# Four-layer graph network on 8 cores: converting DMAs, early layer-0 products, no jump, and a bias by matmul

## The chip, the cores and the metric

The kernel runs on all 8 cores of one Trainium2 chip. Each core computes two of the 16 graphs and talks to no other. The metric is the device time in microseconds of the slowest core, the median over runs. Names of engines: PE is TensorE, DVE is VectorE, ACT is ScalarE, POOL is GpSimd, SP is SyncE, which here only issues DMAs.

## The reference

`x` is (16, 1024, 256) and `adj` is (16, 1024, 1024), 0 or 1 with one element in 64 set. There are four layers, each followed by `x = layernorm(x + layer(x, adj))`.

```
layers 0 and 2 (gated):
  norm = (sum(|adj|, -1) + 1e-6) ** -0.5          # layer 2: sum(adj)
  f_hom = (adj @ ((x @ theta) * norm)) * norm
  gate  = sigmoid(x @ W_t + b_t)
  out   = elu(gate * f_hom + (1 - gate) * (x @ W_h))
layer 1 (chain):
  curr = x @ W.T; out = w[0] * curr
  3 times: curr = (adj / (adj.sum(2) + 1e-9)) @ curr; out += w[k] * curr
  out = leaky_relu(out + conv_b)
layer 3:  out = adj @ (x @ weight) + bias
```

## The kernel before, in words

**Tiles and precision.** A graph has T = 8 tiles of 128 nodes, taken in pairs `u` for much of the element work. A core's two graphs are slots 0 and 1, and `ORDER` gives eight steps (layer 0 slot 0, layer 0 slot 1, layer 1 slot 0, and so on), of `place` 0 to 7. PE multiplies in the fp32r format, rounded from fp32. To keep fp32's precision, each factor is held as a high part (rounded) and a low part (the remainder): `xt_hi`, `xt_lo`, `w_hi`, `w_lo`, `f_hi`, `f_lo`. `adj` is 0 or 1 and needs no low part, but PE asks for its copy in the fp32r format.

**A step.** `turn` transposes x by PE into `turn_ps`; ACT's `turned` (L572) takes the high part and DVE's (L817) the low one. `through_weights(step, t)` (L462, L476) multiplies tile t by theta and W_h together (6 matmuls 512 wide) and, in gated layers, by W_t (6 matmuls 256 wide) into one of two logit banks. ACT then copies `side` (L703) and `f_hi` scaled by the norm (L677), DVE makes `f_lo` (L832). In gated layers DVE adds the gate's bias, the same row in every partition, to the logits (`logits`, L825, into `gate`), and ACT takes the tanh of that in place (L638) one round later: `tanh(step, t - 1)` stands behind `high_part(step, t)`. PE's logits of tile t wait until DVE has read those of tile t - 2. Then `product` (L524) computes adj @ f in blocks (m, t): m is the source tile, t the output tile. The first three output tiles are begun together (`BEGUN_TOGETHER`), m on the outside; t = 3 to 7 follow one after the other, with the next step's transposes between them. DVE reads the result (`read_last`, L873), POOL mixes it by the gate (`mix`, L1025 and L1028), ACT takes relu and exp (L643, L645), DVE adds the residual and finds statistics (L898 to L921), POOL turns these into the deviation (`inverse_deviation`, L1035 to L1041), ACT normalises x (L652).

**Loading the adjacency.** The kernel gets `adj` twice, by rows and transposed, as 8 tiles of 128 x 1024 fp32 (512 KB) each, a graph. SP moves all 32 tiles (`PASSED`) through five staging buffers `stage_adj` (L367): 8 row tiles of slot 0, 8 transposed ones, then the same of slot 1. The buffer's next transfer waits for its readers. Row tiles are read by ACT (`degrees`, L583, row sums) and DVE (`mask`, L778 and L784, which ors the sign and low bits of all elements). `LOOKS` says in which round each is looked at; slot 1's first three lie in step 0's product. Transposed tiles are copied into `adj`, which converts them to fp32r: 14 by DVE (L767, places in `COPIES`), two by ACT (L591).

**The flag.** The masks tell whether all elements of `adj` are sure to be 0 or 1 or the like. ACT sums the mask (`mark`, L597), PE adds it over the partitions (`add_marks`, L427, behind round 6 of the weights), DVE makes `odd_graph` (`find_flag`, L791 and L795), and PE reads it into a register (`read_flag`) ahead of the product. `If_eq` takes the fp32r product; `Else` takes a general one in plain fp32. Behind the first product both paths join, so that the taken path jumps over the `Else` body. ACT reads the flag too (`end_sums`). With these inputs the flag is 0.

**The norms.** POOL's `find_norms(step, u)` (L999, L1002) needs two row sums. ACT's `high_part` waits for it at even t. POOL's order between the two layer-0 steps is: mix(0, 0), mix(0, 1), inverse_deviation(0, 0), mix(0, 2), inverse_deviation(0, 1), find_norms(1, 0), mix(0, 3). All engines work their queues in order, and the order is written out by hand.

Of the kernel before, what the change touches and what calls it, by code (L numbers as in the profile page):

```python
# [19 lines left out]
P = 128  # L20
# [36 lines left out]
COPIES = ({5: [0], 6: [1], 7: [2], 8: [3, 4, 5, 6, 7]}, {3: [0], 4: [1], 5: [2], 6: [3], 8: [4, 5]})  # L57

ACT_COPIES = ([], [6, 7])


MARK_BEFORE = (6, 5)
MARKS_AFTER = (6, 6)
# [9 lines left out]
         {(0, True, 3): [0], (0, True, 4): [1], (0, True, 6): [2], (1, False, 0): [3], (1, False, 1): [4],  # L73
# [50 lines left out]
def gnn_stack(nc, x, adj_rows, adj_t, weights, small, out):  # L124
# [9 lines left out]
    with ExitStack() as ctx:  # L134
# [36 lines left out]
        ones = sb("ones", [P, 2], F32R)  # L171
        minus_half = sb("minus_half", [P, T])
# [38 lines left out]
        reload_pass = [sem(f"reload_pass{s}") for s in range(SLOTS)]  # L211
        reload_adj = [sem(f"reload_adj{s}") for s in range(SLOTS)]
# [4 lines left out]
        ones_set = sem("ones_set")  # L217
        half_set = sem("half_set")
# [19 lines left out]
        pe_marks = signal("pe_marks", start)  # L238

# [15 lines left out]
        dve_logit = signal("dve_logit", gated(T))  # L255
# [20 lines left out]

        by_dve = [sum(tiles.values(), []) for tiles in COPIES]
        dve_copied = [sem(f"dve_copied{s}") for s in range(SLOTS)]
        act_copied = [sem(f"act_copied{s}") for s in range(SLOTS)]


        def copied(s, m):
            if m in ACT_COPIES[s]:
                return act_copied[s], ACT_COPIES[s].index(m) + 1
            return dve_copied[s], by_dve[s].index(m) + 1
# [22 lines left out]

        def y_buffer(step, u):
            return y[:, (step.place * PAIRS + u) % Y_BUFFERS]  # L310
# [9 lines left out]
        PASSED = [(s, whole, m) for s in range(SLOTS) for whole in (adj_rows, adj_t) for m in range(T)]  # L320


        def stage_of(s, whole, m):
            n = PASSED.index((s, whole, m))
            return n % STAGES, n // STAGES + 1
# [19 lines left out]
        def _(sp):  # L345
# [10 lines left out]
            def stage_free(s, whole, m):  # L356
                if whole is adj_rows:
                    sp.wait_ge(dve_masked.sem, dve_masked.at(STEPS[s], m + 1))
                    sp.wait_ge(act_degree.sem, act_degree.at(STEPS[s], m + 1))
                else:  # L360
                    sp.wait_ge(*copied(s, m))
                sp.sem_inc(waits_apart, 1)

            for n, (s, whole, m) in enumerate(PASSED):
                if n >= STAGES:
                    stage_free(*PASSED[n - STAGES])
                sp.dma_start(stage_adj[:, n % STAGES, :], whole[s, m]).then_inc(staged[n % STAGES], 16)  # L367
                if n == 2 * T - 1:
                    load_half_x(1, 0)
                if n == 2 * T + 1:  # L370
                    load_half_x(1, 1)
                if n == 2 * T + 3:
                    sp.dma_start(second_weight, weights[:, FIRST]).then_inc(load_second, 16)
# [25 lines left out]
        def _(pe):  # L399
# [37 lines left out]
            def through_weights(step, t):  # L437
# [28 lines left out]
                if step.gated:  # L466
# [4 lines left out]
                    if t >= 2:  # L471
                        pe.wait_ge(dve_logit.sem, dve_logit.at(step, t - 1))
                    elif t == 1 and step.before():
                        pe.wait_ge(dve_last.sem, dve_last.at(step.before(), T))
                    for n, (x_part, w_part, k) in enumerate(parts):
                        last = nc.tensor.matmul(logit_bank(step, t), x_part[:, k, tile], w_part[:, k, first + 2, :],  # L476
                                                start=n == 0, stop=n == len(parts) - 1)
# [3 lines left out]
            def bank_free(step, stage, t):  # L481
# [5 lines left out]
                if stage == 0 and t == 2:  # L487
                    if step.gated:
                        pe.wait_ge(dve_logit.sem, dve_logit.at(step, T))
# [674 lines left out]
```

## Time and profile before

| | us |
|---|---|
| median of 3 runs (338.99 to 340.03) | 340.02 |
| the profiled execution, whole | 340.34 |
| its span on the slowest core (core 5) | 338.2 |
| spans of the eight cores | 333.0 to 338.2 |
| PE busy | 303.7 |
| DVE busy | 231.2 |
| ACT busy | 155.3 |
| POOL busy | 149.4 |

The core read 21.37 MB, nearly all in the first 93 us, all issued by SP. All times in the rows below are microseconds from the span's start on core 5. Matmuls are pipelined, so one's duration overlaps the next; the distance between starts tells the pace. The granted clock is the share of TensorE's full 2.4 GHz that was granted in a stretch; the level below is 1.2 GHz.

### The profile page before, as it was taken

To read this page: it belongs to the slowest core of one execution; us is meant where nothing else is said; L and a number is where in the kernel's file an instruction comes from. 1 tells how busy PE (TensorE), PEld (TensorE's weight loads), DVE (VectorE), ACT (ScalarE), POOL (GpSimd) and SP (SyncE) were. 2 spreads that over 40 slices of the span, in tenths; PEclk is the share of its full clock that TensorE was granted. 3 is DMA by queue.
4 is the path that set the end of the run, shared out by engine and by line. 5 is a ranking of instruction groups with operands and counts; after the bars stand their busy time and mean duration, and the time that the engine had idled before them with its cause. 6 is when DMAs were issued, how large, how long until landed. Compare 5 with 4: busy or idle time off the path is not lost.

```text
span 338.2 us, 6088 instructions; the slowest of 8 cores (333.0 to 338.2 us)
## 1 busy us (share of the span) xinstructions
PE 303.7 (90%) x2244; PEld 287.4 (85%) x2244; DVE 231.2 (68%) x483; ACT 155.3 (46%) x337; POOL 149.4 (44%) x236
## 2 busy tenths in 40 slices
PE   2787898879895999999999999999999999799992
PEld 1676797757885999999999999989998999799991
DVE  0679479887899777438874445784598649977452
ACT  2678136686475344202533211375266626533622
POOL 0115057783587840001881000533656365984732
PEclk9999879999999799999999999999999999999998
DMA  6987996347500000000000000000000000000131
GB/s 189 309 292 195 278 323 236 123 145 245 210 0 2 2 0 2 0 2 2 1 2 0 2 0 2 0 4 0 2 0 3 0 2 0 1 2 2 43 144 68
DMA packets 6947, 23.93 MB, mean 71 GB/s; under 512 B 768, under 2 KB 1152, under 8 KB 6656
## 3 DMA queue, kind: packets, MB, share of 16 engines
q1 hardware_dynamic: 6912, 23.47, 21.8%
q8 instruction: 22, 0.36, 0.4%
q14 instruction: 13, 0.11, 0.1%
HBM read 21.37 MB, written 2.10 MB: 69 GB/s over the span
## 4 chain that ended last, share of the span: by engine, by line
PE 49%; DVE 23%; DMA 9%; POOL 7%; issue 5%; ACT 4%; SPq 1%; DVEq 0%; POOLq 0%; ACTq 0%
PE product_ps L524 36%; PE x_ps L462 5%; DMA stage_adj<-in_adj_t 5%; DVE y L902 5%; DMA stage_adj<-in_adj_rows 4%; DVE y L898 3%; DVE abs_adj L778 3%; PE product_ps L462 2%; DVE f_lo L832 2%; PE turn_ps L419 2%; PE product_ps L476 2%; POOL mixed L1028 2%; DVE xt_lo L817 2%; PE logit_ps L476 2%; DVE stats L916 1%
## 5 line engine op out<-in xcount | busy, mean ns | idle before, releaser
L524 PE MATMUL product_ps<-f_hi,adj 128*128 128x256 f32 x768 | 191.4, 289 | 5.0 <-DVE adj L767 2.3
L524 PE MATMUL product_ps<-f_lo,adj 128*128 128x256 f32 x768 | 187.8, 284 | 0.0
L524 PEld LDWEIGHTS product_ps<-f_hi,adj 128*128 128x128 f32 x768 | 148.7, 194 | 7.0 <-issue 4.5
L524 PEld LDWEIGHTS product_ps<-f_lo,adj 128*128 128x128 f32 x768 | 148.8, 194 | 0.0
L1035 POOL TENSOR_SCALAR rstd<-mean_var 128x2 f32<-128x2 f32 x32 | 8.8, 276 | 119.0 <-DVE mean_var L921 118.5
L652 ACT ACTIVATE x<-y,shift,rstd 128x256 f32<-128x256 f32 x63 | 34.2, 594 | 27.7 <-POOL shift L1041 27.7
L572 ACT ACTIVATE xt_hi<-turn_ps 128x512 fp32r<-128x512 f32 x32 | 18.9, 596 | 59.0 <-PE turn_ps L419 59.0
L832 DVE SCALAR_TENSOR_TENSOR f_lo<-product_ps,norms,f_hi 128x256 fp32r<-128x256 f32 x40 | 19.2, 479 | 27.4 <-ACT f_hi L738 25.7
L462 PE MATMUL x_ps<-w_hi,xt_hi 128*128 128x512 f32 (+1 forms) x80 | 29.6, 370 | 4.0 <-DVE w_lo L927 1.9
L817 DVE TENSOR_TENSOR xt_lo<-turn_ps,xt_hi 128x512 fp32r<-128x512 f32 x32 | 21.8, 684 | 13.7 <-ACT xt_hi L572 13.7
L738 ACT ACTIVATE f_hi<-product_ps,norms 128x256 fp32r<-128x256 f32 x32 | 14.5, 471 | 35.7 <-PE product_ps L524 35.7
L846 DVE SCALAR_TENSOR_TENSOR side<-product_ps,norms,side 128x256 f32<-128x256 f32 x48 | 22.6, 474 | 9.7 <-PE product_ps L524 9.7
L462 PE MATMUL x_ps<-w_lo,xt_hi 128*128 128x512 f32 (+1 forms) x80 | 29.2, 364 | 0.0
L462 PE MATMUL x_ps<-w_hi,xt_lo 128*128 128x512 f32 (+1 forms) x80 | 28.8, 360 | 0.0
L1025 POOL TENSOR_TENSOR mixed<-mixed,gate 128x512 f32<-128x512 f32 x16 | 21.1, 1318 | 15.4 <-DVE mixed L873 15.4
L419 PE MATMUL turn_ps<-identity,x 128*128 128x128 f32 x128 | 19.8, 283 | 8.2 <-DMA x<-in_x 6.7
L1028 POOL TENSOR_TENSOR mixed<-mixed,side 128x512 f32<-128x512 f32 x16 | 24.8, 1549 | 1.3
L1039 POOL TENSOR_TENSOR rstd<-rstd,minus_half 128x2 f32<-128x2 f32 x32 | 23.1, 723 | 2.7
L873 DVE SCALAR_TENSOR_TENSOR mixed<-product_ps,norms,side 128x256 f32<-128x256 f32 x32 | 14.7, 473 | 12.5 <-PE product_ps L524 12.3
L583 ACT ACTIVATE f_hi<-stage_adj 128x1024 fp32r<-128x1024 f32 x16 | 17.0, 1064 | 12.6 <-DMA stage_adj<-in_adj_rows 12.6
L419 PEld LDWEIGHTS turn_ps<-identity,x 128*128 128x128 f32 x128 | 15.3, 146 | 8.5 <-issue 7.5
L902 DVE SCALAR_TENSOR_TENSOR y<-expo,y 128x512 f32<-128x512 f32 x16 | 21.8, 1363 | 0.5
(93 smaller groups left out, 529.6 us busy)
## 6 DMA issues: line engine op xcount, KB each, us to landing
stage_adj<-in_adj_rows SPq DMA_DIRECT2D x16, 512.0 KB, 9.4
stage_adj<-in_adj_t SPq DMA_DIRECT2D x16, 512.0 KB, 5.4
x<-in_x SPq DMA_DIRECT2D x4, 512.0 KB, 10.6
stage_adj<-in_weights SPq DMA_DIRECT2D x1, 1024.0 KB, 5.1
out<-x SPq DMA_DIRECT2D x1, 1024.0 KB, 4.1
out<-x SPq DMA_DIRECT2D x3, 256.0 KB, 2.5
gate<-in_weights SPq DMA_DIRECT2D x1, 512.0 KB, 6.6
constants<-in_small SPq DMA_DIRECT2D x1, 258.5 KB, 7.7
```

Of the source, the lines that this page charges most:

```text
L419: last = nc.tensor.transpose(turn_ps[u % 2][:, k, t * P:(t + 1) * P], xs[s][:, 2 * u + t, k * P:(k + 1) * P], identity[:, :])
L462: last = nc.tensor.matmul(x_bank(step, t)[:, 0:width * D], x_part[:, k, tile], w_part[:, k, first:first + width, :], start=n == 0, stop=n ...
L524: last = nc.tensor.matmul(product_bank(step, stage, t), block, f, start=(m == 0 and part is f_hi), stop=(m == T - 1 and part is f_lo))
L572: nc.scalar.activation(xt_hi[:, :, 2 * u * P:(2 * u + 2) * P], turn_ps[u % 2][:, :, :], ACT.Copy).then_inc(act_xt_hi.sem, 1)
L652: last = nc.scalar.activation(xs[step.slot][:, t, :], y_buffer(step, u)[:, t % 2, :], ACT.Identity, scale=rstd[:, t:t + 1], bias=shift[:, ...
L817: nc.vector.tensor_tensor(xt_lo[:, :, at], turn_ps[u % 2][:, :, :], xt_hi[:, :, at].bitcast(F32), ALU.subtract).then_inc(dve_xt.sem, 1)
L832: nc.vector.scalar_tensor_tensor(f_lo[:, b, t, :], source, scale, f_hi[:, b, t, :].bitcast(F32), ALU.mult, ALU.subtract).then_inc(dve_f.se ...
L846: nc.vector.scalar_tensor_tensor(side[:, t, :], source, norms[:, s, CONV + stage + 1, t:t + 1], side[:, t, :], ALU.mult, ALU.add).then_inc ...
L902: nc.vector.scalar_tensor_tensor(to, expo[:, u % 2], -1.0, to, ALU.add, ALU.add).then_inc(dve_y.sem, 1)
L1025: nc.gpsimd.tensor_tensor(mixed[:, u % 2], mixed[:, u % 2], pair(gate, u), ALU.mult).then_inc(pool_mul.sem, 1)
L1028: nc.gpsimd.tensor_tensor(mixed[:, u % 2], mixed[:, u % 2], pair(side, u), ALU.add).then_inc(pool_mix.sem, 1)
L1039: nc.gpsimd.tensor_tensor(at, at, minus_half[:, 0:2], ALU.pow).then_inc(pool_rstd.sem, 1)
```

## The change

**Transposed tiles.** They no longer pass through `stage_adj`. POOL issues a DMA for each, straight from `adj_t` into `adj`, from fp32 to fp32r, with a semaphore `adj_loaded` of its own. Slot 0's tiles 0 to 2 are issued behind find_norms(0, 0), tiles 3 to 7 behind find_norms(0, 1); slot 1's tiles 0 to 3 behind mix(0, 1) and 4 to 7 behind mix(0, 2), once slot 1's x has landed. The copies of DVE and ACT are gone. SP passes only 16 row tiles; it issues slot 1's x and one matrix when slot 0's transposed tile 4 has landed, and slot 1's rows when tile 6 has. Slot 1's first three row tiles are looked at in rounds 5, 6 and 7 of product 0 in place of 3, 4 and 6.

**Products in front of the flag.** In layer 0 PE computes the blocks m = 0 to 6 of the first three output tiles before it reads the flag, and the rest (`begun=True`) behind it. `add_marks` moves into this part, ahead of m = 3 (slot 0) or m = 1 (slot 1), and `find_flag` behind DVE's last weight round. ACT's mark comes at round 7 and 6, in place of 6 and 5. If the flag is set, PE gives the begun sums up.

**No jump.** Everything behind the first product is now inside the taken branch, with the second `If` nested in it.

**The bias.** In layer 0 a seventh matmul adds the bias to the logits: `chosen` has ones in rows 0 and 64 and zeros elsewhere, `bias_parts` holds the rounded bias in rows 0 to 63 and its remainder in 64 to 127. ACT's tanh reads the logits from PSUM, and PE's logits of tile t now wait for the tanh of tile t - 2. Layer 2 is as before.

```diff
             for n, (s, m) in enumerate(PASSED):
                 if n >= STAGES:
                     stage_free(*PASSED[n - STAGES])
+                sp.dma_start(stage_adj[:, n % STAGES, :], adj_rows[s, m]).then_inc(staged[n % STAGES], 16)
                 if n == 1:
                     load_half_x(0, 1)
+                if n == T - 1:
+                    adj_there(X_BEHIND)
+                    load_half_x(1, 0)
+                    load_half_x(1, 1)
+                    sp.dma_start(second_weight, weights[:, FIRST]).then_inc(load_second, 16)
+                    adj_there(ROWS_BEHIND)
...
+        def logit_read(step, t):
+            counted = act_gate if step.layer == 0 else dve_logit
+            return counted.sem, counted.at(step, t + 1)
...
                     if t >= 2:
-                        pe.wait_ge(dve_logit.sem, dve_logit.at(step, t - 1))
+                        pe.wait_ge(*logit_read(step, t - 2))
...
+                    if step.layer == 0:
+                        if step.place == 0 and t == 0:
+                            pe.wait_ge(bias_split, 2)
+                        last = nc.tensor.matmul(logit_bank(step, t), chosen[:, :], bias_parts[:, :],
+                                                start=False, stop=True)
                     last.then_inc(pe_logit.sem, 1)
...
-            def product(step, stage, general):
+            def product(step, stage, general, begun=None):
...
+                ahead = (T - 1) * together
+                if begun is not None:
+                    blocks = blocks[ahead:] if begun else blocks[:ahead]
...
+                    if begun is False and (m, t) == (MARKS_ROUND[step.slot], 0):
+                        add_marks(step)
...
-                            pe.wait_ge(*copied(step.slot, m))
+                            pe.wait_ge(adj_loaded[step.slot][m], 16)
...
                 if step.layer == 0:
+                    product(step, 0, False, begun=False)
                     read_flag(step)
...
             before_products(STEPS[0])
             with pe.If_eq(odd[0], 0):
-                product(STEPS[0], 0, False)
+                product(STEPS[0], 0, False, begun=True)
+                before_products(STEPS[1])
+                with pe.If_eq(odd[1], 0):
+                    from_second_product(False)
+                with pe.Else():
+                    from_second_product(True)
             with pe.Else():
+                give_up_begun(STEPS[0])
                 product(STEPS[0], 0, True)
-            before_products(STEPS[1])
...
             def tanh(step, t):
+                if step.layer == 0:
+                    act.wait_ge(pe_logit.sem, pe_logit.at(step, t + 1))
+                    nc.scalar.activation(gate[:, t, :], logit_bank(step, t), ACT.Tanh,
+                                         scale=0.5).then_inc(act_gate.sem, 1)
+                    return
...
+            def load_adj(s, m):
+                pool.dma_start(adj[s][:, m, :], adj_t[s, m]).then_inc(adj_loaded[s][m], 16)
+
+            def load_second(n):
+                if not SECOND_LOADS[n]:
+                    return
+                pool.wait_ge(load_x[1][1], 16)
+                pool.sem_inc(waits_apart, 1)
+                for m in SECOND_LOADS[n]:
+                    load_adj(1, m)
```

## Rows read from the trace of the kernel before

**Rows 1.** The page's chain of waits: shares by engine.

```profile
PE 49%; DVE 23%; DMA 9%; POOL 7%; issue 5%; ACT 4%; SPq 1%; DVEq 0%; POOLq 0%; ACTq 0%
```

**Rows 2.** Windows: stretch; length; busy (x) of PE, PEld, DVE, ACT, POOL; PEclk; DMA; GB/s.

```profile
24.00:36.00 12.00, 9.78 (x48) 7.93 (x47) 10.25 (x18) 9.95 (x26) 5.08 (x7) 0.86 0.76 209
...
36.00:43.00 7.00, 4.71 (x37) 4.30 (x36) 3.83 (x6) 0.63 (x2) 0.82 (x1) 0.99 0.94 301
...
62.00:82.00 20.00, 17.24 (x92) 13.32 (x91) 17.00 (x30) 15.66 (x40) 14.68 (x18) 1.00 0.57 170
...
130.00:160.00 30.00, 30.00 (x254) 30.00 (x253) 18.09 (x39) 7.50 (x16) 1.35 (x4) 1.00 0.01 2
```

**Rows 3.** Timeline of PE to 46 us: start, duration; idle before in brackets.

```profile
19.32 0.28 PE L476 MATMUL logit_ps<-w_hi,xt_hi 128*128 128x256 f32 x1
...
20.28 0.40 PE L462 MATMUL x_ps<-w_lo,xt_hi 128*128 128x512 f32 x1
...
32.10 0.19 PE L427 MATMUL turn_ps<-marks,ones 128*1 128x1 f32 x2 [1.82 <-ACT abs_adj L597]
...
33.39 0.63 PE L462 MATMUL x_ps<-w_hi,xt_hi 128*128 128x512 f32 x1
...
35.95 0.30 PE L524 MATMUL product_ps<-f_hi,adj 128*128 128x256 f32 x1
...
43.05 0.55 PE L524 MATMUL product_ps<-f_hi,adj 128*128 128x256 f32 x1 [2.31 <-DVE adj L767]
```

**Rows 4.** Timeline of ACT (ScalarE).

```profile
22.51 0.43 ACT L638 ACTIVATE gate<-gate 128x256 f32<-128x256 f32 x1
...
65.63 0.47 ACT L677 ACTIVATE f_hi<-x_ps,norms 128x256 fp32r<-128x256 f32 x1 [3.11 <-POOL norms L1002]
...
67.66 0.42 ACT L638 ACTIVATE gate<-gate 128x256 f32<-128x256 f32 x1
...
71.99 0.41 ACT L638 ACTIVATE gate<-gate 128x256 f32<-128x256 f32 x1
...
74.94 0.41 ACT L638 ACTIVATE gate<-gate 128x256 f32<-128x256 f32 x1
```

**Rows 5.** Timeline of DVE (VectorE).

```profile
13.29 1.23 DVE L778 SCALAR_TENSOR_TENSOR abs_adj<-stage_adj,abs_adj 128x1024 int32<-128x1024 int32 x1 [1.08 <-DMA stage_adj<-in_adj_rows]
...
45.14 1.34 DVE L873 SCALAR_TENSOR_TENSOR mixed<-product_ps,norms,side 128x256 f32<-128x256 f32 x3 [0.95 <-PE product_ps L524]
...
60.85 0.25 DVE L921 BATCH_NORM_AGGREGATE mean_var<-stats 128x2 f32<-128x6 f32 x2
...
88.54 0.88 DVE L873 SCALAR_TENSOR_TENSOR mixed<-product_ps,norms,side 128x256 f32<-128x256 f32 x2 [1.06 <-PE product_ps L524]
```

**Rows 6.** Timeline of POOL (GpSimd).

```profile
46.13 1.30 POOL L1025 TENSOR_TENSOR mixed<-mixed,gate 128x512 f32<-128x512 f32 x1 [8.07 <-DVE mixed L873]
...
54.01 0.99 POOL L1035 TENSOR_SCALAR rstd<-mean_var 128x2 f32<-128x2 f32 x1 [1.92 <-DVE mean_var L921]
...
61.29 1.00 POOL L1035 TENSOR_SCALAR rstd<-mean_var 128x2 f32<-128x2 f32 x1 [1.93 <-DVE mean_var L921]
...
64.89 0.71 POOL L1002 TENSOR_TENSOR norms<-norms,minus_half 128x2 f32<-128x2 f32 x1
```

**Rows 7.** Timeline of PE from 60 us.

```profile
60.12 0.47 PE L462 MATMUL x_ps<-w_hi,xt_hi 128*128 128x512 f32 x1 [1.58 <-issue]
...
65.83 0.28 PE L476 MATMUL logit_ps<-w_hi,xt_hi 128*128 128x256 f32 x1
...
81.71 0.35 PE L524 MATMUL product_ps<-f_hi,adj 128*128 128x256 f32 x1 [0.63 <-issue]
```

**Rows 8.** Groups of the first 110 us: count, busy, mean ns, idle before.

```profile
L767 DVE CAST adj<-stage_adj 128x1024 fp32r<-128x1024 f32 x14 | 10.6, 763 | 5.1 <-DMA stage_adj<-in_adj_t 5.1
...
L825 DVE TENSOR_TENSOR gate<-logit_ps,constants 128x256 f32<-128x256 f32 x8 | 3.3, 415 | 0.2 <-PE logit_ps L476 0.2
```

**Rows 9.** SP's DMA issues: start, time for all of them, count.

```profile
34.72 0.44 SPq L348 DMA_DIRECT2D x<-in_x  x1
...
37.67 1.35 SPq L367 DMA_DIRECT2D stage_adj<-in_adj_rows  x2
```

More of the change, by code:

```diff
@@ L211, in gnn_stack @@
         reload_pass = [sem(f"reload_pass{s}") for s in range(SLOTS)]
+        adj_loaded = [[sem(f"adj_loaded{s}_{m}") for m in range(T)] for s in range(SLOTS)]
         reload_adj = [sem(f"reload_adj{s}") for s in range(SLOTS)]
@@ L238, in gnn_stack @@
         pe_marks = signal("pe_marks", start)
+        pe_begun = signal("pe_begun", start)
         act_xt_hi = signal("act_xt_hi", every(PAIRS))
@@ L317, in looked_at, with stage_of @@
             return [(STEPS[s], m) for s in range(SLOTS) for m in LOOKS[s].get((step.place, in_products, t), [])]
-        PASSED = [(s, whole, m) for s in range(SLOTS) for whole in (adj_rows, adj_t) for m in range(T)]
-        def stage_of(s, whole, m):
-            n = PASSED.index((s, whole, m))
+        PASSED = [(s, m) for s in range(SLOTS) for m in range(T)]
+        def stage_of(s, m):
+            n = PASSED.index((s, m))
             return n % STAGES, n // STAGES + 1
@@ L476, in through_weights @@
                         last = nc.tensor.matmul(logit_bank(step, t), x_part[:, k, tile], w_part[:, k, first + 2, :],
[L477 removed]
+                                                start=n == 0, stop=step.layer > 0 and n == len(parts) - 1)
+                    if step.layer == 0:
[3 more added lines that the diff above has]
+                                                start=False, stop=True)
                     last.then_inc(pe_logit.sem, 1)
@@ L526, in product @@
                                                 stop=(m == T - 1 and part is f_lo))
+                    if begun is False and (m, t) == blocks[-1]:
+                        last.then_inc(pe_begun.sem, 1)
                     if m == T - 1:
@@ L542, in before_products, with give_up_begun @@
                             turn(STEPS[0], u)
-                    if step.layer == 0 and t == MARKS_AFTER[step.slot]:
-                        add_marks(step)
                 if step.layer == 0:
+                    product(step, 0, False, begun=False)
                     read_flag(step)
+            def give_up_begun(step):
+                for t in range(BEGUN_TOGETHER[step.place]):
+                    nc.tensor.matmul(product_bank(step, 0, t), xt_hi[:, 0, 0:P], xt_hi[:, 0, 0:D], start=False, stop=True)
             def from_second_product(general):
-                product(STEPS[1], 0, general)
+                if general:
+                    give_up_begun(STEPS[1])
+                product(STEPS[1], 0, general, begun=None if general else True)
                 for step in STEPS[2:]:
@@ L941, in _ @@
                         mask(*tile)
-                    if step.layer == 0:
-                        if t == MARKS_AFTER[step.slot] + 1:
-                            find_flag(step)
-                        for m in COPIES[step.slot].get(t, []):
-                            copy_tile(step, m)
-                    if step.gated:
+                    if step.gated and step.layer:
                         logits(step, t)
@@ L1086, in _ @@
                     find_norms(step, 0)
+                if step.place == 0:
+                    for m in FIRST_LOADS[0]:
+                        load_adj(0, m)
                 if before is not None and before.gated:
@@ L1097, in _ @@
                         find_norms(step, u + 1)
+                    if step.place == 0 and u == 0:
+                        for m in FIRST_LOADS[1]:
+                            load_adj(0, m)
                     if step.place == 1 and u == 0:
```

95 lines of the change are left out of this document (45 added, 50 removed).

## The prediction

> **What bounds the kernel now.** The chain of waits comes first: 49% of it lies on PE, and the rest on DVE, DMA and POOL [rows 1]. The windows say where. From 130 to 160 us PE is busy all 30.00 us with 254 matmuls, one in 0.118 us; late stretches like this are bound by PE, and the change leaves them alone. In 24 to 36 us PE is busy 9.78 of 12.00 at a granted clock of 0.86, in 36 to 43 us 4.71 of 7.00 with DMA at 301 GB/s, in 62 to 82 us 17.24 of 20.00 [rows 2]. So what the change can move is the part up to the second graph's layer-0 product. I follow four marks through it: W0, the end of the first graph's weight products (35.95 in the trace, [rows 3]); R0, VectorE's first read of product 0 (45.14, [rows 5]); N, the second graph's first norms (POOL's L1002 of 64.89 ends at 65.60, [rows 6]); R1, the first read of product 1 (88.54, [rows 5]). Behind R1 the two kernels do the same work in the same order, so R1's shift is taken as the shift of the whole.
>
> What ends last before each mark: PE waits 1.82 us for ScalarE's mark at 32.10, then 2.31 us for the copy of an adjacency tile at 43.05 [rows 3]. Between R0 and N POOL is the narrow one: 20.46 us, of which it is idle 1.92 and 1.93 us, both for VectorE's statistics [rows 6]; ScalarE then waited 3.11 us for the norms [rows 4]. From N ScalarE and PE run side by side to 81.08 (81.71 less the 0.63 us wait for the flag, [rows 7]).
>
> **Up to W0.** The mark's wait of 1.82 us goes, and with it the lower clock level behind it (1.2 GHz; the window's mean is 0.86, [rows 2]): matmuls of 0.63 us where the same ones take 0.40 [rows 3]. But logit tile t may only start when tile t-2 has been read, and in layer 0 its reader is now ScalarE's tanh, which comes one round later and behind that round's row sums. In the trace logit tile 2 starts on PE at 19.32 [rows 3], while tanh of tile 0 ends at 22.51 + 0.43 = 22.94 [rows 4]. PE so stands 3.6 us there. Behind it are one logit tile and five whole tiles. A whole tile is 6 matmuls of width 512 at two pitches of 0.118 and 7 of width 256 (the seventh is the bias): 1.42 + 0.83 = 2.25 us. 22.94 + 0.83 + 5 x 2.25 = 35.0. A wait of 1.82 us was followed by a lower clock up to 35.95, which cost 1.5 us [rows 3]; I charge the longer wait the same: W0 = 36.5, so +0.5. The bias matmuls alone are 8 x 0.118 = 0.9 us a graph, inside this. VectorE's 8 bias additions of 0.42 us a graph go [rows 8]; they lay beside PE. Its new work (three memsets, two passes over the bias, some 0.8 us by that row) comes ahead of the mask at 13.29, where it stood 1.08 us for the row tile [rows 5].
>
> **W0 to R0.** The begun part is 7 x 3 x 2 = 42 matmuls, 5.0 us. It waits at its third bank for tanh of tile 7, some 0.5 us behind the last logit. Then tile 7 and its drain, 0.5 us. VectorE finds the flag meanwhile, so I cost the flag and the marks' matmul at nothing; if PE read it only after the last begun matmul it would be the 0.63 us of [rows 7]. R0 = 36.5 + 6.0 = 42.5, against 45.14: -2.6. That holds if tile 7 has landed. The 14 copies of VectorE (0.76 us each, [rows 8]) and two on ScalarE are gone, so only bytes count: x, three matrices, one bias, 8 row tiles and 8 transposed tiles are 10.35 MB, at 301 GB/s [rows 2] 34.4 us, from about 2 us on: 36.4. The next graph's x and a matrix start behind tile 4; if all their 1.31 MB came first, 40.8. PE asks for tile 7 at about 42, so there is 1 us of cover. The row tiles share with the first three transposed ones from 17 us on; row tile 3 is needed on arrival and may be up to 1 us late, which I leave to the range.
>
> **R0 to N.** POOL's busy part is 20.46 - 3.85 = 16.6 us. It gains 8 DMA issues, in two fours between its mixes, and behind them wait its statistics, the norms, and by the norms ScalarE's f_hi. No transfer is issued by POOL in the trace. The bounds are 0.42 us (SP's issue of an x half at 0.44 [rows 9] is about this) and 1.3 us (a whole POOL pass over 512 columns, the 1.30 of [rows 6]); SP's issues of adjacency tiles are 1.35 / 2 = 0.68. I take 0.5, near SP's rows. POOL's path is 16.6 + 8 x 0.5 = 20.6 us; VectorE's statistics end at 60.85 + 0.25 = 61.10, the norms 4.5 us later; with one mask of 1.23 us [rows 5] moved behind them that path is 61.10 - 45.14 - 1.2 + 4.5 = 19.3. So N = 42.5 + 20.6 = 63.1, -2.5. POOL's other 8 issues lie at 16 to 27 us, where it is mostly idle. The jump goes: PE's 1.58 us before 60.12 [rows 7]. I give it nothing, as PE then waits for VectorE's last read and for N. At this join the Trainium skill (Runtime: NRT & Kernel Launch, Instruction fetch mechanics) says that a taken branch whose target is outside the loaded pages stalls for a fetch; the 1.58 us of "issue" agrees. By it 1.6 us would go from PE there, and by the wait behind it none from the end.
>
> **N to R1.** In the trace logit tile 2 starts at 65.83 on PE [rows 7]; on ScalarE tanh of tile 0 ends at 68.08, of tile 1 at 72.40, of tile 2 at 75.35 [rows 4]. With logits tied to tanh, tile 2 starts at N + 2.5 and is through with tile 3's weight part at N + 2.5 + 0.83 + 1.42 = 4.7, and logit tile 3 waits 2.1 us, to N + 6.8. Logit tile 4 starts at N + 9.7, and three tiles of 2.25 follow: 9.7 + 0.83 + 6.75 = N + 17.2. I add 0.3 for a clock that may fall in the 2.1 us wait: 17.5, where it was 81.08 - 65.60 = 15.5. Then 6.0 us to R1 as above, where it was 88.54 - 81.08 = 7.46: the two waits for copies go and the flag comes beside matmuls. R1 = 63.1 + 17.5 + 6.0 = 86.6, -1.9. The second graph's 16 tiles are 8.4 MB, 28 us of the 44 between R0 and R1, and the last four are issued near 60, so no transfer binds.
>
> **Sum.** +0.5 - 3.1 + 0.1 + 2.0 - 1.4 = -1.9 us. The profiled execution took 340.34 us, 2.1 beyond its span of 338.2, and would take 338.4; the median of the three runs shown is 340.02, 0.3 less, so I predict 338.1.
>
> **Rivals.**
> Costly issues on POOL: each costs 1.0 us. Then N is 42.5 + 24.6 = 67.1 and the whole +2.1: 342.1, slower. It decides from 0.5 + 1.9 / 8 = 0.74 us an issue. For it: POOL's descriptors are made by its own cores and its smallest passes run to 1.00 us when VectorE is busy [rows 6]; against it: SP's rows. With 1.3 us it is +4.5, 344.5. The Trainium skill (DMA: Bandwidth & Descriptors, SWDGE vs HWDGE vs iDMA) says that a converting DMA must come from GpSimd, whose core computes the descriptors in software, slower than the hardware path; the table at its head gives about 1 us to the first byte. No row here shows it; by that figure the estimate would be 342.1. Chance 0.27.
> Cheap issues and no clock loss: an issue of 0.34 us or less leaves VectorE's path, 19.3, and both lower-clock charges (1.5 and 0.3) fail to come: -1.9 - 1.3 - 1.8 = -5.0, 335.0. For it: the wait of 1.58 us at 60.12 left the next matmul of 512 columns at 0.47 us [rows 7]; against it: 3.6 us is longer. Chance 0.22.
> Conversion slows the transfers: at half the rate the 4.19 MB of the first graph cost 13.9 us more, tile 7 lands at 50 or later and R0 is 8 us behind my 42.5; 346 or above. For it: nothing in the trace moves with conversion; against it: as little. Chance 0.07.
> The change does nothing: the 1 us of cover, the row tile and the flag eat the 1.9 us; 340.0. Chance 0.08.
> The forecast has 0.36.
>
> **How the numbers follow.** A measurement of this kernel tells 0.3%, 1.0 us, from no change. Faster: the forecast mostly (an issue under 0.62 us), the cheap case, a little of the rest: 0.54. Same, issues of 0.62 to 0.87 us and the case of nothing: 0.18. Slower: costly issues mostly, and slow transfers: 0.28. The forecast's own range is 336.5 to 339.5. The range of all reaches from the cheap case, 334.5, to 343.5, short of 1.3 us an issue, and leaves out slow transfers.
>
> **What would show it.** PE idle about 3.6 us before logit tile 2 at 19 us and a lower clock behind; no wait for a copy at 43; R0 near 42.5; POOL's own issues with 0.5 us each between its mixes; N near 63; PE waiting for tanh at N + 4.7; no "issue" wait between product 0 and the next weights; R1 near 86.6. Wrong if R0 stays at 45 (tiles late), if POOL's issues take 0.74 us or more, or if PE doesn't wait for tanh.

## The result and the profile after

The changed kernel takes 338.5 us (median of 20 runs), the kernel before 339.67 in the same session: a ratio of 0.9971, interval 0.9959 to 0.9983, so 1.0 us (0.6 to 1.4) faster. The forecast was 338.1 us and -1.9. The profiled execution's slowest core is core 7, with a span of 336.6 us against 338.2 before.

The windows of the kernel after, to be set against [rows 2] (stretch, length, busy time and count of PE, PEld, DVE, ACT, POOL, then granted clock, DMA share, GB/s):

```profile
24.00:36.00 12.00, 11.84 (x60) 9.98 (x59) 6.79 (x9) 9.01 (x22) 4.97 (x9) 0.87 1.08 327
36.00:43.00 7.00, 6.91 (x58) 6.54 (x56) 0.81 (x3) 1.51 (x5) 0.62 (x1) 1.00 0.98 319
...
62.00:82.00 20.00, 18.52 (x91) 15.40 (x91) 10.60 (x13) 14.90 (x37) 12.83 (x14) 0.85 0.55 183
...
130.00:160.00 30.00, 30.00 (x254) 30.00 (x253) 17.94 (x42) 7.51 (x15) 1.35 (x4) 1.00 0.00 1
```

From 36 to 43 us PE is now busy throughout (4.71 of 7 before). From 62 to 82 us it is busier too, but at a granted clock of 0.85 where it had been 1.00: part of the busy time is work at the lower of its two levels, 1.2 GHz. VectorE fell from 17.00 to 10.60 us there. Late stretches are as they were.

PE's timeline after (start, duration, idle time before and what ended it), answering [rows 3] and [rows 7]:

```profile
22.71 0.39 PE L477 MATMUL logit_ps<-w_hi,xt_hi 128*128 128x256 f32 x1 [3.12 <-ACT gate L655]
...
24.86 0.63 PE L463 MATMUL x_ps<-w_hi,xt_hi 128*128 128x512 f32 x1
...
36.59 0.28 PE L482 MATMUL product_ps<-bias_parts,chosen 128*128 128x256 f32 x1
...
54.92 0.40 PE L463 MATMUL x_ps<-w_hi,xt_hi 128*128 128x512 f32 x1
...
61.95 0.58 PE L477 MATMUL product_ps<-w_hi,xt_hi 128*128 128x256 f32 x1 [3.26 <-DVE mixed L885]
...
70.41 0.38 PE L477 MATMUL product_ps<-w_hi,xt_hi 128*128 128x256 f32 x1 [0.94 <-ACT gate L655]
...
73.34 0.38 PE L477 MATMUL logit_ps<-w_hi,xt_hi 128*128 128x256 f32 x1 [0.45 <-ACT gate L655]
```

The waits for the mark and for a tile's copy are gone. In their place PE waits 3.12 us for ScalarE's tanh before logit tile 2, and runs at 0.63 us a matmul behind that wait; it waits again for tanh at 70.41 and 73.34. The first graph's weights end with the bias matmul at 36.59 + 0.28.

VectorE's and POOL's timelines after, answering [rows 5] and [rows 6]:

```profile
39.51 0.15 DVE L803 TENSOR_SCALAR odd_graph<-turn_ps 1x1 int32<-1x1 f32 x1 [2.09 <-PE turn_ps L428]
...
42.82 1.27 DVE L885 SCALAR_TENSOR_TENSOR mixed<-product_ps,norms,side 128x256 f32<-128x256 f32 x3 [3.17 <-PE product_ps L535]
...
58.02 0.25 DVE L933 BATCH_NORM_AGGREGATE mean_var<-stats 128x2 f32<-128x6 f32 x2
...
87.05 0.88 DVE L885 SCALAR_TENSOR_TENSOR mixed<-product_ps,norms,side 128x256 f32<-128x256 f32 x2 [2.06 <-PE product_ps L535]
```

```profile
49.34 2.25 POOL L1012 DMA_DIRECT2D adj<-in_adj_t  x4
...
56.49 2.25 POOL L1012 DMA_DIRECT2D adj<-in_adj_t  x4
58.81 0.65 POOL L1063 TENSOR_SCALAR rstd<-mean_var 128x2 f32<-128x2 f32 x1
...
61.96 1.65 POOL L1030 TENSOR_TENSOR norms<-norms,minus_half 128x2 f32<-128x2 f32 x1
```

R0 is 42.82, R1 87.05, and N is 61.96 + 1.65 = 63.61. An issue by POOL costs 2.25 / 4 = 0.56 us.

The page's DMA queues after (packets, MB, share of 16 engines; POOL's transfers are the software ones), then its DMA issues (count, KB each, median us to landing):

```profile
q1 hardware_dynamic: 4608, 15.08, 14.2%
q0 software_dynamic: 2304, 8.39, 7.9%
...
stage_adj<-in_adj_rows SPq DMA_DIRECT2D x16, 512.0 KB, 9.3
adj<-in_adj_t POOLq DMA_DIRECT2D x16, 512.0 KB, 9.6
```

The converting transfers take 0.94% of the DMA engines' time for each MB, as the plain ones do (7.9 / 8.39 and 14.2 / 15.08), and land about as fast as those beside them. So the rival in which conversion halves the rate is out. From 24 to 36 us 327 GB/s were moved where it had been 209.

**The marks on all cores.** Cores of one execution differ: in the kernel before, R0 lies between 40.1 and 45.1 us. The prediction's rows came from core 5, the latest. So the table gives the median of the eight cores, read from each core's timelines, for every kernel; times in us. The metric is the slowest core's time, so the latest core's R1 counts as well: 88.5 before, 87.1 after, 81.8 in e1. "W0" and "W1" are the ends of the two graphs' last weight matmuls. "Time" is the ratio to the kernel before, with its interval, and the ratio times 340.

| kernel | W0 | R0 - W0 | N - R0 | W1 - N | R1 - W1 | R1 | ratio | time |
|---|---|---|---|---|---|---|---|---|
| before | 33.7 | 8.1 | 20.8 | 15.5 | 7.4 | 86.2 | 1 | 340 |
| after | 34.2 | 5.95 | 20.8 | 17.5 | 6.0 | 84.4 | 0.9971 (0.9959 to 0.9983) | 339.0 |
| e1, bias on VectorE | 32.7 | 6.4 | 20.8 | 14.6 | 6.1 | 80.5 | 0.9826 (0.9807 to 0.9846) | 334.1 |
| e2, before with bias matmul | 35.0 | 6.7 | 20.9 | 18.2 | 5.6 | 87.2 | 1.0041 (1.0026 to 1.0056) | 341.4 |
| e4, dearer issues | 34.5 | 5.95 | 29.6 | 17.4 | 6.0 | 93.5 | 1.0223 (1.0196 to 1.0250) | 347.6 |
| e5, jump restored | 35.6 | 5.95 | 20.8 | 17.7 | 6.0 | 86.1 | 0.9966 (0.9943 to 0.9989) | 338.8 |
| e6, flag in front | 35.3 | 5.6 | 20.8 | 17.8 | 5.6 | 85.2 | 0.9963 (0.9940 to 0.9985) | 338.7 |
| e7, e1 and issues early | 32.5 | 6.7 | 26.6 | 14.6 | 6.1 | 86.9 | 0.9993 (0.9968 to 1.0018) | 339.8 |
| e8, converting DMAs alone | 34.8 | 6.0 | 20.7 | 15.6 | 5.75 | 84.0 | 0.9925 (0.9893 to 0.9956) | 337.5 |
| e9, e1 and four issues later | 32.5 | 6.5 | 20.75 | 15.4 | 6.1 | 81.2 | 0.9817 (0.9784 to 0.9851) | 333.8 |
| e10, tanh first in the round | 32.5 | 7.2 | 20.8 | 15.8 | 5.9 | 81.8 | 0.9879 (0.9850 to 0.9907) | 335.9 |
| e11, no products ahead, late mark | 32.8 | 10.4 | 20.8 | 14.6 | 9.1 | 87.2 | 1.0042 (1.0026 to 1.0058) | 341.4 |

From R1 to the end every one of these kernels needs 249.5 to 249.9 us by the same reading. Which cores are late differs from execution to execution, so the R1 of one profile and the ratio of the runs may part by 1 to 2 us, as for e5. A column's difference between kernels is steadier than R1.

### The profile page after: what moved, and what is told of

Its sections match the earlier page's. It is cut to its first block, busy times and chain, and to the rows that moved or that the text cites. A ratio compares the mean times of both kernels' runs of the same rounds, so it can differ in the third digit from the quotient of the medians.

```text
span 336.6 us, 6092 instructions; the slowest of 8 cores (332.9 to 336.6 us)
## 1 busy us (share of the span) xinstructions
PE 305.2 (91%) x2260; PEld 289.7 (86%) x2260; DVE 217.8 (65%) x458; ACT 153.1 (45%) x335; POOL 156.3 (46%) x252
## 3 DMA queue, kind: packets, MB, share of 16 engines
q1 hardware_dynamic: 4608, 15.08, 14.2%
q0 software_dynamic: 2304, 8.39, 7.9%
## 4 chain that ended last, share of the span: by engine, by line
PE 55%; DVE 17%; POOL 9%; DMA 7%; ACT 6%; issue 5%; SPq 2%; POOLq 0%; DVEq 0%; ACTq 0%
PE product_ps L535 38%; DMA stage_adj<-in_adj_rows 7%; PE x_ps L463 7%; DVE y L914 4%; PE product_ps L463 3%; DVE y L910 2%; PE logit_ps L477 2%; POOL mixed L1056 2%; PE product_ps L477 2%; PE turn_ps L420 2%; POOL mixed L1053 2%; DVE mixed L885 1%; POOL rstd L1067 1%; DVE stats L928 1%; DVE f_lo L844 1%
## 5 line engine op out<-in xcount | busy, mean ns | idle before, releaser
L535 PEld LDWEIGHTS product_ps<-f_hi,adj 128*128 128x128 f32 x768 | 147.2, 192 | 3.2 <-DVE f_lo L844 1.2
L1063 POOL TENSOR_SCALAR rstd<-mean_var 128x2 f32<-128x2 f32 x32 | 7.7, 241 | 113.2 <-DVE mean_var L933 112.6
L757 ACT ACTIVATE f_hi<-product_ps,norms 128x256 fp32r<-128x256 f32 x32 | 14.5, 472 | 35.3 <-PE product_ps L535 35.3
L829 DVE TENSOR_TENSOR xt_lo<-turn_ps,xt_hi 128x512 fp32r<-128x512 f32 x32 | 21.8, 685 | 12.0 <-ACT xt_hi L596 11.7
L1053 POOL TENSOR_TENSOR mixed<-mixed,gate 128x512 f32<-128x512 f32 x16 | 21.1, 1316 | 14.1 <-DVE mixed L885 14.1
L885 DVE SCALAR_TENSOR_TENSOR mixed<-product_ps,norms,side 128x256 f32<-128x256 f32 x32 | 14.6, 472 | 17.0 <-PE product_ps L535 17.0
L914 DVE SCALAR_TENSOR_TENSOR y<-expo,y 128x512 f32<-128x512 f32 x16 | 21.8, 1364 | 0.5
L844 DVE SCALAR_TENSOR_TENSOR f_lo<-x_ps,norms,f_hi 128x256 fp32r<-128x256 f32 x24 | 11.5, 481 | 15.4 <-ACT f_hi L698 15.2
```

The lines of the kernel that those rows point to most:

```text
L535: last = nc.tensor.matmul(product_bank(step, stage, t), block, f, start=(m == 0 and part is f_hi), stop=(m == T - 1 and part is f_lo))
L829: nc.vector.tensor_tensor(xt_lo[:, :, at], turn_ps[u % 2][:, :, :], xt_hi[:, :, at].bitcast(F32), ALU.subtract).then_inc(dve_xt.sem, 1)
L844: nc.vector.scalar_tensor_tensor(f_lo[:, b, t, :], source, scale, f_hi[:, b, t, :].bitcast(F32), ALU.mult, ALU.subtract).then_inc(dve_f.se ...
L914: nc.vector.scalar_tensor_tensor(to, expo[:, u % 2], -1.0, to, ALU.add, ALU.add).then_inc(dve_y.sem, 1)
L1053: nc.gpsimd.tensor_tensor(mixed[:, u % 2], mixed[:, u % 2], pair(gate, u), ALU.mult).then_inc(pool_mul.sem, 1)
```

## The experiments

All of them leave the computation whole. "e1" and so on are the rows of the table.

**e1: the bias back on VectorE, the rest of the change kept.**

```diff
-            counted = act_gate if step.layer == 0 else dve_logit
-            return counted.sem, counted.at(step, t + 1)
+            return dve_logit.sem, dve_logit.at(step, t + 1)
...
-                    if step.layer == 0:
-                        last = nc.tensor.matmul(logit_bank(step, t), chosen[:, :], bias_parts[:, :], ...)
...
-                    if step.gated and step.layer:
+                    if step.gated:
                         logits(step, t)
```

> The changed kernel with one part undone: in layer 0 VectorE adds the gate's bias again (16 additions of 0.42 us), PE has no seventh matmul, and PE's logits of tile t wait for VectorE's reading of tile t - 2. Theory A (the tanh as reader is what costs, +2.0 us between N and R1 and the whole of the 3.1 us wait before logit tile 2 at 19.6 us): W0 falls from 36.8 to about 33.5, R0 from 42.8 to about 39.5 (transposed tile 7 lands near 38.7 and then binds), N from 63.6 to about 60.5, N to the end of the weights from 17.2 to 15.5, R1 from 87.05 to 82.5 or so: the time 4 to 5 us under the changed kernel's 338.5, about 334. Theory B (the bias on PE pays, since VectorE is the fuller engine): VectorE's additions come back on its path, the wait for tanh is replaced by a wait for the additions, and the time is 338 to 340.

Measured: 333.57 us, 0.9826. The largest wait of PE before the product is now 0.76 us, for VectorE. The windows of e1:

```profile
24.00:36.00 12.00, 10.01 (x59) 7.93 (x58) 8.69 (x16) 9.77 (x26) 4.92 (x9) 1.00 1.07 327
36.00:43.00 7.00, 6.79 (x54) 6.25 (x54) 1.65 (x5) 0.54 (x3) 2.21 (x3) 1.00 1.01 317
62.00:82.00 20.00, 18.05 (x115) 15.25 (x113) 13.82 (x27) 14.34 (x38) 12.78 (x17) 1.00 0.48 163
```

The granted clock is 1.00 in both stretches where the kernel after has 0.87 and 0.85; VectorE has its additions back (10.60 to 13.82 us) and they delay nothing. W0 is 1.5 us earlier in the median and 3.4 on the latest core (36.87 to 33.46), and W1 - N is 2.9 shorter. The clock is not what gives the 2.9: this core and one other of e1 keep 1.00 behind PE's wait of 3.38 us (up to 59.49 here), on the other six it is 0.50 to 0.63 over the next 4 us, and W1 - N is 14.6 on all eight. Theory A stands, with about 5 us for the bias part. One detail missed: transposed tile 7 doesn't bind R0; PE goes through the begun blocks without a wait for a tile.

**e2: the bias part alone, on the kernel before.** The edit is the change's own bias part.

> The kernel before with one part of the change alone: the layer-0 bias by a matmul, tanh from PSUM, PE's logits waiting for tanh. Theory A: W0 3 us later than 35.95 (wait of about 3.5 us before logit tile 2, lower clock behind it), but the product then waits less for the copy of tile 6 at 43, so R0 only 0.5 us later; N to the end of the weights +1.7, of which the waits for copies at 86 to 88 us take back 1: R1 +1 to +1.5, the time near 341. Theory B (a relieved VectorE helps): 8 x 0.42 us fewer on VectorE in the ACT and DVE bound stretch 62 to 82 us, the time 1 to 3 us under the kernel before.

Measured: 340.81 us, 1.0041. PE's timeline of e2:

```profile
21.79 0.58 PE L484 MATMUL logit_ps<-w_hi,xt_hi 128*128 128x256 f32 x1 [3.36 <-ACT gate L653]
...
67.15 0.39 PE L484 MATMUL logit_ps<-w_hi,xt_hi 128*128 128x256 f32 x1 [1.90 <-ACT gate L653]
```

The waits are the ones forecast, but W0 moves by 1.3 us and not by 3, as PE no longer waits for the mark behind them. The part alone costs 1.4 us on the kernel before and 4.9 on the better one: there other waits (for the mark, for copies) stand behind and absorb most of it, as W0 +1.3, W1 - N +2.7 and R0 - W0 and R1 - W1 shortened by 1.4 and 1.7 show.

**e4: a dearer issue.** Behind each of POOL's issues for the second graph stands one pow and a wait for it.

```diff
                 for m in SECOND_LOADS[n]:
                     load_adj(1, m)
+                    nc.gpsimd.tensor_tensor(rstd[:, T - 2:T], norms[:, 0, ABS_NORM, 0:2], minus_half[:, 0:2],
+                                            ALU.pow).then_inc(spent, 1)
+                    pool.wait_ge(spent, m + 1)
```

> The changed kernel with one pow of 0.72 us and its semaphore, 0.8 to 0.9 us in all, behind each of POOL's 8 DMA issues for the second graph: an issue costs 1.4 us in place of 0.56. If POOL's path from R0 to N sets N, and R1's shift is the shift of the whole: N +6.2 (8 x 0.85 less 0.6 of slack), R1 and the time +6 us, 344.5. If the norms aren't what ends last, or if a shift of R1 is given back later, +2 us or less.

Measured: 346.75 us, 1.0223. POOL's timeline of e4:

```profile
50.03 0.58 POOL L1013 DMA_DIRECT2D adj<-in_adj_t  x1 [0.30 <-POOL rstd L1022]
50.63 0.73 POOL L1022 TENSOR_TENSOR rstd<-norms,minus_half 128x2 f32<-128x2 f32 x1
51.65 0.57 POOL L1013 DMA_DIRECT2D adj<-in_adj_t  x1 [0.30 <-POOL rstd L1022]
```

One issue with its pow takes 51.65 - 50.03 = 1.62 us, 1.06 more than an issue, so the eight add 8.5 and not the 6.8 that I had put in. N - R0 grew by 8.8 and R1 by about 9, the time by 8.6 by ratio. The slack of 0.6 us that I had put in isn't there. So POOL's path does decide when it is dear, a shift of R1 reaches the end whole, and the rival of costly issues named a real mechanism.

**e7: all eight issues ahead of POOL's mixes, on e1.**

```diff
-SECOND_LOADS = ([], [0, 1, 2, 3], [4, 5, 6, 7])
+SECOND_LOADS = ([0, 1, 2, 3, 4, 5, 6, 7], [], [])
...
+                if step.place == 0:
+                    load_second(0)
                 if step.gated:
                     mix(step, 0)
-                if step.place == 0:
-                    load_second(0)
```

> VectorE adds the layer-0 bias (as in the run with that part undone), and POOL issues all 8 transposed tiles of the second graph ahead of mix(0, 0), where it idles 5.6 us, in place of between its mixes. Theory A: 4 to 5 us from the bias part, and 0.5 us more because the issues leave POOL's path (VectorE's statistics then end last before the norms): about 333.5. Rival: the sum of the prediction, 8 x 0.56 = 4.5 us off a path of 20.8, of which VectorE's path of 19.3 lets 1.3 us through: 332.7. A third: 4.2 MB of transposed tiles now share the queue engines with the second graph's row tiles, which come late for rounds 5 to 7, and it is slower than the run with only the bias part undone.

Measured: 339.67 us, 0.9993: 5.7 us lost against e1, more than any of the three had. POOL's timeline of e7:

```profile
42.77 4.34 POOL L1001 DMA_DIRECT2D adj<-in_adj_t  x8 [5.35 <-DMA x<-in_x]
47.13 1.31 POOL L1042 TENSOR_TENSOR mixed<-mixed,gate 128x512 f32<-128x512 f32 x1
```

POOL stands 5.35 us at the wait for the second graph's x, which all issues keep, until 42.77; the issues then take 4.34, and mix(0, 0) starts at 47.13 where it could have at about 42. VectorE's residual, its xt_lo and PE's transposes queue behind it: N - R0 grew from 20.8 to 26.6. I had counted POOL's 5.6 idle us as free and overlooked that the wait inside the moved block ends at the same time as the idleness. Row tiles were not the cause: VectorE waits 4.50 us for POOL's mixed tile, up to 49.85, and for no row tile from R0 to N.

**e9: the second four issues behind mix(0, 3), on e1.**

```diff
-                if step.place == 0:
-                    load_second(2)
...
                 if before is not None and before.gated:
                     mix(before, PAIRS - 1)
+                if step.place == 1:
+                    load_second(2)
```

> The changed kernel without the bias part, and with transposed tiles 4 to 7 of the second graph issued behind mix(0, 3) in place of mix(0, 2), so that 2.25 us of issues leave POOL's path ahead of the norms; they land by 72 us, 4 us before the product. Theory A (VectorE's statistics end at 55.8 us and POOL's issues hold the next step by only 0.5 us): N and the time 0.5 us less, 333.1. Rival (the prediction's sum: issues lengthen N by their full 2.25 us less what VectorE's path lets through, 1.3): 332.3. Slower only if mix(0, 3), the exp behind it or the next norms are late by the moved 2.25 us: +1 to +2.

Measured: 334.21 us, 0.9817, the same as e1 within the intervals. POOL's timeline of e9:

```profile
51.97 1.62 POOL L1045 TENSOR_TENSOR mixed<-mixed,side 128x512 f32<-128x512 f32 x1
55.52 1.00 POOL L1052 TENSOR_SCALAR rstd<-mean_var 128x2 f32<-128x2 f32 x1 [1.93 <-DVE mean_var L922]
...
59.01 1.64 POOL L1019 TENSOR_TENSOR norms<-norms,minus_half 128x2 f32<-128x2 f32 x1
```

POOL now idles 1.93 us where the issues stood, and N - R0 is 20.75, as ever. The issues had lain in a wait for VectorE's statistics. So VectorE's path sets N in the kernel after, but narrowly: there the statistics end at 58.02 + 0.25 = 58.27 and POOL takes them up at 58.81, and in e4 all that was added to the issues reached N. W1 - N is 0.8 longer than in e1, as the issues now stand ahead of the second graph's later norms; it is so on all eight cores, also on the one whose clock stays at 1.00.

**e5: the jump restored**, all else as after: the second graph's weights stand behind both paths of the first `If` again.

> The changed kernel with the join restored: both paths of the first If meet behind the first graph's product, so PE jumps there. Theory A (the prediction's): PE stands some 1.6 us at the join near 54 us and then waits that much less for VectorE's last read of product 0, which it awaited 3.3 us; R1 and the time stay, 338.5 within 0.5. Rival: the 1.6 us reach the end, 340.1.

Measured: 339.27 us, 0.9966, against 0.9971 without the jump. PE's timeline of e5 at the join:

```profile
60.26 0.77 PE L463 MATMUL x_ps<-w_hi,xt_hi 128*128 128x512 f32 x1 [5.86 <-DVE xt_lo L827]
```

The wait at the join is 5.86 us, not 1.6. The releaser named had long been done: in the kernel after the same matmul starts at 54.92, right behind the product. In e8 it is 4.78 us, put down to "issue". The instruction queue on the pages of e5 and of the kernel after (packets, MB, share of 16 engines):

```profile
q8 instruction: 22, 0.36, 0.5%
...
q8 instruction: 20, 0.33, 0.4%
```

Every kernel with the join has 22 packets, those without it 20, and the DMA records put the two more, of 16 KB, about the join: in e5 one starts at 57.60, 2.7 us ahead of the matmul. Over the eight cores PE waits 1.5 to 3.3 us there in the kernel before, with the DMA engines 0.4 to 0.6 busy around it, and 3.7 to 6.9 us in e5 and e8, with 0.9 to 1.1. That the fuller queues lengthen the stall fits this, but was not tried by itself. The time doesn't change, since PE then waits less for VectorE's last read; W1 - N is 0.2 longer. That removing the jump is worth nothing here holds even at four times my price.

**e6: the flag read ahead of the whole product, the mark in rounds 6 and 5**, bias matmul kept.

```diff
-MARK_BEFORE = (7, 6)
-MARKS_ROUND = (3, 1)
+MARK_BEFORE = (6, 5)
+MARKS_AFTER = (6, 6)
...
                 if step.layer == 0:
-                    product(step, 0, False, begun=False)
                     read_flag(step)
```

> The changed kernel with the begun products undone: the mark goes back to rounds 6 and 5, the flag is found and read ahead of the whole product. Theory A: the marks' sum and the read cost PE 0.6 us a graph, and the mark one round earlier holds ScalarE's tanh, on which PE's logits now wait, by 0.6 us in the first graph and up to 0.5 in the second: the time +1.8 to +2.3, 340.5. Rival (the begun part starts no earlier than the flag would let it, as the flag is ready when the weights end): +0.6 or less, 339. A second rival, that the 5 us of begun products lie where PE would wait for the flag: +4 or more.

Measured: 339.22 us, 0.9963: no difference from the change that the intervals can tell, so theory A fails and the rival of 339 stands. The same edit on e1 is most of e8.

**e8: the converting DMAs alone.** e1, with the edit of e6 and the jump.

> The kernel before with the converting DMAs alone: bias on VectorE, flag in front of the products, jump at the join. Against the run that lacks only the bias part (333.57) it has back the mark's wait of 1.8 us and a lower clock in the first graph (R0 +1.6 to +2), and 0.6 us for the flag and 0.5 for the earlier mark in the second: +2.8, 336.4, still 3 us under the kernel before. Rival 1: the transfers alone bring little, since the kernel before's copies lay beside other work, and the time is 338.5 or more; then the begun products are what paid. Rival 2: the begun products bring nothing without the bias part, 333.6.

Measured: 338.08 us, 0.9925, between the sum (336.4) and rival 1 (338.5). PE's timeline of e8:

```profile
33.24 0.19 PE L427 MATMUL turn_ps<-marks,ones 128*1 128x1 f32 x2 [3.38 <-ACT abs_adj L601]
```

The mark's wait is back with 3.38 us, longer than the 1.82 of [rows 3]: PE comes to it 0.4 us earlier, and ScalarE's mark starts at 31.96 and not 30.80. Both engines wait for late row tiles ahead of it, 0.3 to 0.7 us each; that these now share the DMA queues is the likely reason, not a tested one. So on a base without the bias part the begun products and the late mark are worth 0.9925 - 0.9826, 3.4 us; on a base with it, nothing: there PE is held by tanh and reaches round 6 behind the mark. The bias part costs 1.3 us between e8 and e6, with the jump going too.

**e10: bias matmul kept, tanh of tile t - 1 at the head of ScalarE's round t.**

```diff
                 for t in range(T):
+                    if step.layer == 0 and t >= 1:
+                        tanh(step, t - 1)
                     for tile in looked_at(step, False, t):
                         degrees(*tile)
...
-                    if step.gated and t >= 1:
+                    if step.gated and step.layer and t >= 1:
                         tanh(step, t - 1)
```

> The changed kernel, bias matmul and all, with ScalarE's layer-0 tanh of tile t - 1 moved to the head of round t, ahead of the row sums, the side copy and f_hi. Theory A (what costs is where the reader stands in ScalarE's round, not that it is ScalarE or that PE has a seventh matmul): PE no longer waits before logit tiles 2 and 3; W0 about 1 us earlier, the stretch from the norms to the end of the second graph's weights 15.5 us in place of 17.5, the time 335 to 336, within 2 us of the run with VectorE's additions (333.6). Rival (PE's seventh matmul and the busier ScalarE are what costs): no change, 338 to 339.

Measured: 335.44 us, 0.9879. No wait before logit tile 2 is left in PE's timeline of e10; the longest of the first graph's weights, and one in the begun products, are these:

```profile
22.01 0.38 PE L477 MATMUL product_ps<-w_hi,xt_hi 128*128 128x256 f32 x1 [0.77 <-ACT gate L655]
...
35.83 0.39 PE L535 MATMUL product_ps<-f_hi,adj 128*128 128x256 f32 x1 [1.46 <-ACT gate L655]
```

W1 - N is 15.8, 0.3 more than forecast. The edit gives back 3.1 us of the bias part's 4.9. Of the rest, 0.8 is R0 - W0 (7.2 against 6.4 in e1), where PE waits 1.46 us for the tanh of tile 7, and 1.2 is W1 - N (15.8 against 14.6), of which PE's eight more matmuls (8 x 0.12) could be 0.9. In the first graph they don't show: W0 is 32.5 against 32.7. The seventh matmul was not tried by itself.

**e11: e1 without the begun products, but the mark in rounds 7 and 6 and PE's sum of it behind the weights.**

> The changed kernel without its bias part, and with no products in front of the flag, but with ScalarE's mark in rounds 7 and 6 and PE's sum of it behind the last weights (round 7), as late as in the changed kernel. Theory A (the begun products cover the way from the mark over PE, VectorE and PE's register): PE waits for the flag behind the weights in both graphs, 1 to 2 us each, and the time is 335.5 to 337. Rival (what paid in the begun part is only that PE's weights no longer wait for the mark in round 6, and nothing has to be covered): 333.6 to 334.5, as with the begun products.

Measured: 341.35 us, 1.0042. PE's timeline, then a window of e11:

```profile
35.85 0.19 PE L427 MATMUL turn_ps<-marks,ones 128*1 128x1 f32 x2 [1.76 <-ACT abs_adj L603]
...
37.92 0.55 PE L527 MATMUL product_ps<-f_hi,adj 128*128 128x256 f32 x1 [1.88 <-DVE odd_graph L787]
...
82.62 0.37 PE L527 MATMUL product_ps<-f_hi,adj 128*128 128x256 f32 x1 [1.98 <-DVE odd_graph L791]
```

```profile
36.00:43.00 7.00, 5.12 (x30) 5.11 (x29) 0.54 (x2) 1.16 (x4) 0.62 (x1) 0.58 0.96 309
```

Theory A stands, but was undersized: the way of the flag costs 1.76 + 1.88 us in the first graph, and the granted clock falls to 0.58 in the 7 us behind. R0 - W0 is 4.0 us longer than in e1 and R1 - W1 3.0, 7.3 us in time. Compared with e8 it shows that the mark's early place was a compromise: late, it must be covered by products that don't need the flag.

## Why the prediction came out right, and where its steps did not

**Up to W0: right on the slowest core.** Forecast +0.5 us, to 36.5. Measured 36.87 on the slowest core, and +0.5 in the median of the cores. The wait before logit tile 2 is 3.12 us (3.6 forecast), the matmuls behind it take 0.63 us and the window's clock is 0.87. But the wait is this long on four cores only (2.5 to 3.1 us, with a lower clock behind it, W0 at 35.0 to 36.9); on the other four it is 0.3 to 1.0 us, the clock stays, and W0 is 32.3 to 33.5. Why the cores differ here was not tried. e1 takes the wait away with the bias part, and e10 takes it away with nothing but the order of ScalarE's round: where the reader stands is 3.1 of the 4.9 us that the bias part costs.

**W0 to R0: right in length, its base too late.** Forecast 6.0 us, measured 5.95. The flag is found while begun blocks run (VectorE's L803 at 39.51), as priced. But the 9.2 us that core 5 took before (9.0 by the table's reading) was that core's own; the median was 8.1. The step is worth 2.1 us, not the 3.1 of the sum. The cover of tile 7 held, though nothing tests how much of it there is.

**R0 to N: the right number from the wrong path.** Forecast 20.6 us by POOL with 8 issues at 0.5; measured 20.8 with issues at 0.56. But it was 20.8 before too (20.4 to 20.5 on four cores, core 5 among them, 21.1 to 21.8 on the others), and is 20.75 in e9 with four issues away. VectorE's path is what sets N, and it was undersized: 19.3 forecast, of which the part to its statistics took 58.27 - 42.82 = 15.45 and not 14.8, and the part from there to the norms 63.61 - 58.27 = 5.3 and not 4.5. In the second, POOL's pow took 1.65 us where it had taken 0.71 [rows 6]; at that time VectorE runs a mask, which the change moved there. That is not all of the 0.8: the pass ahead of the pow, beside a mask before and not after, fell from 1.08 to 0.23 us, the last pass of `inverse_deviation` rose from 0.19 to 0.93 beside one, and POOL takes the statistics up some 0.35 us later, behind its issues. The point from which POOL decides is near the 0.56 us that an issue costs; the rival's 0.74 was above it because it counted on the gain of 1.9. That the Trainium skill's table (DMA: Bandwidth & Descriptors) gives about 1 us to the first byte on the GpSimd path led to the estimate of 342.1 in the rival. The trace disagrees with that as a price of POOL's time: POOL was held 0.56 us.

**The jump: right in effect, wrong in size.** Given nothing, and e5 finds nothing. The stall behind it was put at 1.6 us; in e5 it is 5.86. The rule of the Trainium skill (Runtime: NRT & Kernel Launch, Instruction fetch mechanics), that a taken branch to a page not loaded waits for a fetch, agrees with such a stall and with the two more instruction transfers about the join.

**N to R1: right in sum.** PE waits for tanh up to 70.41, N + 6.8, as forecast. W1 - N forecast 17.5, median 17.5; R1 - W1 forecast 6.0, measured 6.0. Inside the first, the parts were other: PE's wait for VectorE's last read, which I had named and charged nothing, is 3.26 us long, and behind it the clock is 0.50 for 4 us; slower matmuls then fill most of the 2.1 us wait for tanh, of which 0.94 is left. The window 62 to 66 us of the kernel after, then of e1:

```profile
62.00:66.00 4.00, 4.00 (x13) 3.27 (x13) 2.82 (x4) 2.37 (x6) 3.92 (x3) 0.50 1.06 300
```

```profile
62.00:66.00 4.00, 4.00 (x23) 3.09 (x21) 4.00 (x6) 2.92 (x8) 3.75 (x4) 1.00 1.04 329
```

In e1 PE waited 3.38 us at the same place and the clock stayed at 1.00 on this core, but not on six of the eight. So a wait of this length may or may not be followed by the lower clock; why is open.

**Sum.** Behind R1 both kernels take 249.6 us, as assumed, and e4 showed it for a shift of 9 us. R1 moved by -1.5 on the slowest core and -1.8 in the median, where -1.9 was forecast; the time moved by -1.0 (-0.6 to -1.4). Part of the difference is the latest core. At R1 it lay 2.4 us behind the median before and 2.6 after, and the unequal wait for tanh goes with this: in the two profiles W0 spreads over 3.6 us between the cores before and over 4.6 after. The rest lies within what the latest core differs by between executions. That 338.1 came within 0.4 us of the measured 338.5 is in part luck: the kernel before read 339.67 beside it and not 340.02, and the shift itself was about half of the forecast.

**The whole, by parts.** Converting DMAs alone 0.9925, 2.5 us. With the begun products and no jump 0.9826, 3.4 more: W0 is 2.1 us earlier, as the mark's wait is gone, and W1 - N 1.0 shorter; e11 shows that the late mark alone would lose 4.0 us against e8, so that it needs the begun products to cover the flag's way. With the bias part on, the jump is worth nothing (e5); without it, it was not tried. The bias by matmul takes 4.9 of these 5.9 back. What I had in the sum for DMAs and begun products was bounded by the tanh wait in front; that they would give 5.9 us without it I did not work out.

The version to keep is e1, the change without its bias part: 333.57 us, 0.9826, which is 1.7% less than the kernel before and 1.5% less than the change. e9 is its equal.

## What to carry to other kernels

When an operation is moved off one engine by letting the next reader take its input directly, look where that reader stands in its engine's order: the producer's buffer is now free only then. Here the whole move lost 5 us, 3 of them by that place, and the 16 operations it saved had cost nothing. Price parts of a change on the base they will meet: the same bias part cost 1.4 us beside old waits and 4.9 beside none, and the begun products paid 3.4 or nothing. And read marks, and the clock, from all cores before a single core's wait becomes a term of the sum.

## What the runs showed of the hardware

A converting DMA of 512 KB, issued by POOL, holds that engine 0.56 us and lands in 9.6 us, against 9.3 for the plain ones beside it, at the same share of the DMA engines for each MB. The lower clock behind a wait isn't settled by the wait's length: behind 1.76 and 1.88 us (e11) the granted clock was 0.58 over 7 us, behind 3.26 us (after) 0.50 over 4 us, behind 3.38 us (e1) 1.00 on two cores and 0.50 to 0.63 over 4 us on six. The stall at a join was 1.58 us in one kernel and 5.86 in another with the same jump, beside DMA queues that were half busy and full. One pow over 128 x 2 on POOL took 0.71 us, or 1.65 beside VectorE's mask.
